# A Householder tridiagonalization step: the order of two GpSimd products and of one VectorE sum

**Profile.** One profiled execution on the slowest core, in us unless ns is written; L12 is line 12 of the kernel. 1 busy time (PEld: TensorE's weight loads), 2 busy tenths in 40 slices (PEclk: granted clock), 3 DMA queues, 4 the chain that ended last, 5 costly groups with the idle time before them and its releaser, 6 DMA issues.

```text
span 1213.4 us, 18341 instructions
## 1 busy us (share of the span) xinstructions
PE 1027.2 (85%) x4559; PEld 768.5 (63%) x4559; DVE 913.8 (75%) x4405; ACT 612.5 (50%) x1931; POOL 246.1 (20%) x796
## 2 busy tenths in 40 slices
PE   4888777777778867872499999999999999999996
PEld 3666666666666532552487988778844445667885
DVE  6999988888888999999778464877644445555776
ACT  2333333333335979670685432114687555555555
POOL 6444444444441010000000000000000000000396
PEclk9999999999999979896699999999999999999998
DMA  5000000000000000000100000000000000000013
GB/s 168 2 2 1 2 1 1 1 1 1 1 2 1 1 1 1 1 1 1 70 1 1 1 1 1 1 1 1 2 0 1 1 0 1 1 1 0 1 47 93
DMA packets 11674, 12.54 MB, mean 10 GB/s; under 512 B 688, under 2 KB 9136, under 8 KB 11312
## 3 DMA queue, kind: packets, MB, share of 16 engines
q1 hardware_dynamic: 11568, 11.37, 3.1%
HBM read 7.17 MB, written 4.19 MB: 9 GB/s over the span
## 4 chain that ended last, share of the span: by engine, by line
PE 50%; DVE 36%; ACT 6%; issue 5%; POOL 1%; DVEq 1%; ACTq 0%; POOLq 0%
PE bank L1898 13%; PE bank L1906 9%; PE bank L1529 6%; DVE whh_sb L543 5%; DVE RT L543 4%; DVE sm L543 3%; DVE sg L802 3%; PE bank L1770 2%; PE bank L1757 2%; ACT OT L1472 2%; DVE sm L733 2%; DVE sg L805 2%; PE bank L1808 2%; PE bank L1796 2%; DVE scr L538 1%
## 5 line engine op out<-in xcount | busy, mean ns | idle before, releaser
L1529 PE MATMUL bank<-RT 128*128 128x128 f32 (+62 forms) x504 | 173.0, 441 | 76.6 <-DVE RT L543 74.1
L1529 PEld LDWEIGHTS bank<-RT 128*128 128x128 f32 x504 | 126.6, 311 | 125.4 <-DVE RT L543 123.2
L1898 PE MATMUL bank<-H,wih_sb 128*128 128x256 f32 (+2 forms) x624 | 203.0, 474 | 2.1 <-ACT OT L1472 2.1
L1472 ACT ACTIVATE OT<-bank,bsum 128x256 f32<-128x256 f32 (+2 forms) x312 | 150.5, 565 | 92.9 <-PE bank L1906 77.6
L1898 PEld LDWEIGHTS bank<-H,wih_sb 128*128 128x128 f32 x624 | 117.3, 190 | 79.2 <-issue 49.0
L1259 ACT ACTIVATE colw<-buf,mt 128x1 f32<-128x1 f32 x126 | 37.2, 295 | 176.2 <-POOL mt L418 176.2
L1906 PE MATMUL bank<-OT,whh_sb 128*128 128x256 f32 (+2 forms) x384 | 113.8, 439 | 3.7 <-DVE OT L1164 3.7
L481 POOL TENSOR_TENSOR lnt<-stx 128x16 f32<-128x16 f32 x3 | 1.0, 336 | 551.6 <-DVE stx L1175 551.6
L1906 PEld LDWEIGHTS bank<-OT,whh_sb 128*128 128x128 f32 x384 | 72.0, 190 | 39.1 <-issue 13.6
L1529 PE MATMUL bank<-RT,buf 128*128 128x127 f32 (+62 forms) x252 | 84.8, 434 | 0.6 <-DVE buf L543 0.4
L1152 DVE TENSOR_TENSOR OT<-OT 128x256 f32<-128x256 f32 (+2 forms) x48 | 23.7, 495 | 73.4 <-ACT OT L1472 73.4
(11 more groups left out here) (479 smaller groups left out, 2481.2 us busy)
## 6 DMA issues: line engine op xcount, KB each, us to landing
out<-X SPq DMA_DIRECT2D x16, 256.0 KB, 2.3
wih_sb<-wih SPq DMA_DIRECT2D x1, 1024.0 KB, 4.9
whh_sb<-whh SPq DMA_DIRECT2D x1, 1024.0 KB, 7.0
mat<-mats SPq DMA_DIRECT2D x1, 704.0 KB, 4.6
adj_sb<-adj SPq DMA_DIRECT2D x1, 64.0 KB, 1.9
adjT_sb<-adj_t SPq DMA_DIRECT2D x1, 64.0 KB, 1.8
X<-x SPq DMA_DIRECT2D x4, 0.5 KB, 10.8
col<-cols SPq DMA_DIRECT2D x1, 23.0 KB, 1.7
```

The costliest lines, as they stand in the source:

```text
L1472: ins = a.activation(cut(to, w), cut(gate_bank(w, h, j), w), GATE_FN[j], bias=bsum[:, 4 * (w - 1) + j:4 * (w - 1) + j + 1])
L1529: return t.matmul(dst, column.to_broadcast([N, N]), sel, start=True, stop=True)
L1898: ins = t.matmul(cut(gate_bank(w, h, j), w), wih_sb[:, w - 1, j * D:(j + 1) * D], x_in, start=(w < SKIPS or i == 0 or j in (0, 2)), stop=( ...
```

**Old kernel.**

| | before |
|---|---|
| median of 3 runs | 1213.91 us (1212.46 to 1215.34) |
| profiled execution, its own time / span | 1215.09 us / 1213.4 us |
| TensorE busy | 1027.2 us (85%) |
| VectorE busy | 913.8 us (75%) |
| ScalarE busy | 612.5 us (50%) |
| GpSimd busy | 246.1 us (20%) |
| mean granted TensorE clock | 0.967 of full speed |

**Task.**

```python
deg = jnp.sum(A, axis=0) + jnp.sum(A, axis=1) - jnp.diagonal(A)
d_inv_sqrt = jnp.where(deg > 0, jax.lax.rsqrt(deg), 0.0)
L_norm = d_inv_sqrt[:, None] * (jnp.diag(deg) - A) * d_inv_sqrt[None, :]
_, U = jnp.linalg.eigh(L_norm)
agg = jnp.einsum('mn,bnd->bmd', U.T, features)
h = jax.nn.relu(agg @ W1 + b1)
return jnp.einsum('nm,bmd->bnd', U, h @ W2 + b2)
...
x = _layernorm(x + _L1_gnn_ref(x, adj, ...), axis=-1)
```

**Modification.** On GpSimd the product that makes -tau (`mt`), with its two waits, moves ahead of the scaled column `SA1` and its two waits. On VectorE the sum `PC`, which reads `SA1`, moves from ahead of `VP` to behind the first update. The wait for `SA1` stands ahead of the first update now, and the wait for the y column ahead of the sum. `Q` waits for `PC` where it waited for `VP`, which comes earlier in the same engine's order. The instructions, their shapes and their number stay.

```diff
@@ GpSimd @@
                 gp.tensor_scalar(dead2[:, k:k + 1], cw(SIG), TINY, 2.0, ALU.is_le, ALU.mult).then_inc(s_flag, 1)
+                pool.wait_ge(s_flag, k + 1)
+                pool.wait_ge(s_rec, k + 1)
+                gp.tensor_scalar(mt[:, k:k + 1], dead2[:, k:k + 1], -2.0, sc(TAU), ALU.add, ALU.mult).then_inc(s_mt, 1)
                 pool.wait_ge(s_s, k + 1)
                 pool.wait_ge(s_a, k + 1)
                 gp.tensor_scalar(cw(SA1), A[:, k + 1:k + 2], snorm[:, k:k + 1], None, ALU.mult).then_inc(s_sa1, 1)
-                pool.wait_ge(s_flag, k + 1)
-                pool.wait_ge(s_rec, k + 1)
-                gp.tensor_scalar(mt[:, k:k + 1], dead2[:, k:k + 1], -2.0, sc(TAU), ALU.add, ALU.mult).then_inc(s_mt, 1)
@@ VectorE @@
                     axpy(XC, cw(XT4), sc(KAP), sc(YN)).then_inc(s_xc, 1)
-                dve.wait_ge(s_yc, k + 1)
-                dve.wait_ge(s_sa1, k + 1)
-                pc = did(v.tensor_tensor(cw(PC), bank[2][:, 0:1], cw(SA1), ALU.add))
                 need(n1)
                 dve.wait_ge(s_pr, k + 1)
                 vp = did(axpy(sc(VP), bank[6][:, k + 1:k + 2], s, sc(N1)))
                 dve.wait_ge(s_scaled, 2 * k + 1)
+                dve.wait_ge(s_sa1, k + 1)
                 upd = did(axpy(A[:, J], bank[6][:, J], cw(MTV), A[:, J]))
-                need(vp)
+                dve.wait_ge(s_yc, k + 1)
+                pc = did(v.tensor_tensor(cw(PC), bank[2][:, 0:1], cw(SA1), ALU.add))
+                need(pc)
                 need(did(axpy(sc(Q), cw(MTV), sc(VP), cw(PC))))
                 dve.wait_ge(s_scaled, 2 * k + 2)
                 axpy(A[:, J], VB[:, J], sc(Q), A[:, J]).then_inc(s_a, 1)
```

**After the run.** Change in run time: +1.2%.

The kernel became slower: 1227.68 us (median of 4 runs, 1227.59 to 1230.95) against 1213.93 us (median of 4 runs of the kernel before, one more than in the table above), a ratio of 1.012 with a 95% interval of 1.0099 to 1.014. Of the kernels tried further down, one run in 4 of the VectorE part alone took 1501.36 us and one in 10 of the change without the sum 1897.45 us; both were slow states and stand in no ratio. The profiled execution took 1227.7 us with a span of 1226.0 us, 12.6 us more than before. The page has VectorE at 929.2 us (76%), GpSimd at 252.7 us (21%), and the same 18341 instructions.

What follows compares the result with a forecast made beforehand. Two nearly tied loops were taken to bound each step. The second update at 0.26 + 0.60 = 0.86 us behind XC meant about +0.01 us over 126 steps, some 1 us, giving 1215.0 us, range 1209.0 to 1220.0 us.

Steps and rivals of the forecast that it cites:

- two loops nearly tie: In each step, XC over x row and norm against XC over A's updates and y row; sample steps 2.74 and 2.78 us.
- the stretch from the first update to the second: On VectorE, with the sum added and Q waiting for it, 0.43 us was to become 0.60 us.
- -tau would come up to 0.29 us earlier: On GpSimd, -tau no longer behind the scaled column; MTV up to 0.29 us earlier, first update from 0.46 to 0.26 us.
- MTV's gain: MTV up to 0.29 us earlier, so that the first update on VectorE need not wait for it.
- 0.08 us on the second update at 0.04 us of a step: From two sample steps: second update 0.81 or 0.89 us behind XC, step 2.74 or 2.78 us long.
- +0.01 us for a step: Net loss per step, second update 0.86 us behind XC; over 126 steps some 1 us in all.
- the wide early steps: There the first update streams longer, so the y loop more likely binds and the loss shows; no size given.
- The strongest way to end slower: Y loop binds in most steps, second update 0.05 us later: 6.3 us, or 1220 us; slower by over 0.2% had chance 0.33.

Runs made afterwards that it cites:

- the VectorE part alone: The change with GpSimd's old order put back (scaled column ahead of -tau), the sum still behind the first update; 1229.06 us, ratio 1.0123 to the kernel before.
- the GpSimd part alone: The change with VectorE's old order put back (sum in front of VP), -tau still ahead of the scaled column; 1235.7 us, ratio 1.0171 to the kernel before.

**Why the prediction was wrong.**

The main cause of the 13.8 us: the sum stands between the two updates of `A` now, and what waits for it, Q, stands right behind it. Q is the column that scales the second update, so that this one starts 1.05 us behind the write of XC instead of 0.85 us (medians of 119 steps). The next y row starts that much later, and the loop over `A` and the y row becomes the one that ends last in most steps. Three runs show it. With the sum left out and all else of the change kept the kernel took 1213.61 us; with the sum moved in front of the first update, 1212.83 us; with GpSimd's order put back and the sum left behind the first update, 1229.06 us.

XC is the column that the next step's x row is spread from, MTV the column that ScalarE scales by -tau for the first update, and line 755 the first instruction behind the loop.

- The prediction held that two loops nearly tie, one over XC and the norm, one over the updates and the y row. This was right. Before the change the chain of what ended last goes through ScalarE's norm in 54 of 119 steps and through the second update in 64; after it, in 18 and 101.
- It put the stretch from the first update to the second at 0.60 us with the sum in it. Measured: 0.64 us in the median, 0.62 us in a step 46 columns wide. Nearly right.
- It held that -tau would come up to 0.29 us earlier, the scaled column's duration, and that the first update would therefore start 0.26 us behind XC instead of 0.46 us, as in the one step that it read, or 0.40 us, the median. **This is the step that failed.** The first update starts 0.41 us behind XC after the change in the median, and 0.38 instead of 0.41 us in the mean. In the wide half of the steps nothing was gained (0.41 against 0.40 us in the median); in the narrow half it was 0.33 against 0.40 us. The scaled column did not hold -tau up by its duration; it filled time in which -tau had to wait for VectorE's reciprocal. Without it GpSimd idles 48.8 us there. Counted from the start of the reciprocal, -tau starts at 0.34 us instead of 0.43 us, but its own record is 0.33 us long instead of 0.27 us, so that MTV ends at 1.00 us instead of 1.02 us (medians). With GpSimd's order put back, in the steps that the sum had made longer, -tau started at 0.34 us too: the scaled column was done by then.
- What was left of MTV's gain the late scaled column took. It ends 0.31 us behind XC, where it ended 0.2 us ahead of it, and the first update starts 0.10 us behind that end. With GpSimd's order put back, the first update starts at 0.39 us. So GpSimd's new order has a share of about 0.02 us of the 0.20 us, some 2 us of the reduction's 17.2 us: with that order put back line 755 starts at 391.3 us instead of 393.3 us.
- It weighed 0.08 us on the second update at 0.04 us of a step, and took +0.01 us for a step. In the mean the second update came 0.16 us later (1.02 instead of 0.86 us) and a step became 0.137 us longer (3.014 against 2.877 us), 16.3 us over 119 steps. So the weight was nearer to nine tenths than to a half, and the delay itself was several times what was put in. The prediction also held that the loss would show most in the wide early steps. That was right: there 0.19 us of delay made a step 0.18 us longer, in the narrow half 0.13 us made it 0.09 us longer (means).
- The strongest way to end slower was put at 1220 us, with the second update 0.05 us later in every step and the loop over the y row binding. The mechanism is the one that came, with 0.16 us in the mean instead of 0.05. The upper end of the range, 1220.0 us, rested on the same 0.05 us and was too low for the same reason.
- The stages behind the reduction have no term in the prediction. In the profiles they took 4.6 us less (17.2 us lost by line 755, 12.6 us at the end), with the same instructions; where a stretch could be matched, 154 matmuls took 24.9 us at a granted clock of 1.00 and 26.6 us at 0.94. Runs of the kernel before alone spread over 1212.57 us at a mean granted clock of 0.972 to 1215.46 us at 0.967, so these runs do not show whether the change has a part in it.

The spacings here go from start to start, since bars overlap: VP starts 0.14 us behind XC, whose bar is 0.22 us long, while Q, which needs the sum's result, starts 0.18 to 0.19 us behind a sum whose bar is 0.15 us long. The Trainium skill, "Perfetto Trace Analysis", section "Per-instruction lifecycle", states for VectorE and ScalarE instructions that the reported bar lasts until the write is acknowledged. The overlap of VP with XC agrees with that; no run here shows the acknowledgement itself.

**What to carry to other kernels.**

Before one product is moved ahead of another on an engine, look at what the moved one waits for: the one in front may be filling that wait, and then its duration is no gain. The sum, a record of 0.15 us whose result the next instruction needs, cost 0.19 us between the two updates, where a chain of dependent instructions runs, and nothing where VectorE was waiting for another engine: 17 us of the reduction behind the first update and none of it in front, a quarter of a microsecond earlier in the step. When two loops tie, so that each ends last in about half of the steps, price a delay on either nearly in full, over all steps: here 0.16 us of delay made a step 0.14 us longer.

**What the runs showed of the hardware.**

- From the end of a record on one engine to the start of the one on another engine that waits for it, the traces have gaps that differ by pair of engines. From VectorE's reciprocal to GpSimd's -tau it was 0.18 us (152.14 + 0.16 to 152.48 in the kernel after); from GpSimd's scaled column to VectorE's sum 0.11 us (151.20 + 0.30 to 151.61 with the GpSimd part alone); from GpSimd's -tau to ScalarE 0.04 us (152.48 + 0.33 to 152.85), from ScalarE's MTV to VectorE's first update 0.03 to 0.04 us in the medians before the change.
- GpSimd's product for -tau has a mean record of 277 ns in the kernel before, where it follows the scaled column with hardly any idle time between (1.4 us in 121 steps), and 313 ns in the kernel after, where GpSimd idles 0.42 us in front of it. The length of the idle time does not set it: with GpSimd's order put back it follows the scaled column again, with 4.3 us of idle time between in 117 steps, and its mean record is 311 ns. Why it is longer was not tried.
